# Last block of a convolution and attention kernel: left tile summed by TensorE, reciprocal in halves, checks on ScalarE, one more tile on GpSimd

## What was changed

In the last block GpSimd sums one tile more (tile 19; the list there has 8 entries instead of 7). The left tile is no longer added to the total by VectorE: TensorE sums it with a matmul against a matrix with a block of ones for each image, into the same PSUM columns, ahead of the matmuls for the total. The reciprocal is taken in two halves of 224 columns. GpSimd scales and adds y for the first half, VectorE for the second, and each half is stored by a DMA of its own. The two sums for the check of the last block become three ScalarE copies with accumulated sums, of the total, of the left tile and of the reciprocals. GpSimd makes the block matrix at the start. The added names of semaphores are left out below.

```diff
@@ -65,7 +65,8 @@
 SAMPLE = 64
 MARGIN = 52.0
 
-SUMMED = 3 * ALL
+SUMMED = 3 * ALL + 1
+HALF = BP // 2
 SLOTS = 10
 STACKS = BLOCKS
 PE_CONV = 1
@@ -119,7 +120,7 @@
     if a <= BLOCKS:
         return [1, 5, 9, 13, 17]
 
-    return [1, 4, 7, 10, 13, 16, 19, 21] if a < LAST else [1, 3, 6, 8, 11, 13, 16]
+    return [1, 4, 7, 10, 13, 16, 19, 21] if a < LAST else [1, 3, 6, 8, 11, 13, 16, 19]
 
 
 def join_at(a):
@@ -164,7 +165,7 @@
             d = self.dve[a, FULL - 1]
             if a == LAST:
                 self.joined[a] = self.dve[a, join_at(a)] + 1
-            d += 2
+            d += 2 * (a < LAST)
             self.dve[a, FULL] = d
             if 0 < a < LAST:
                 d += 1
@@ -194,6 +195,7 @@
         self.ident = sb("ident", [128, 128])
         self.ident_b = sb("ident_b", [128, 128], BF16)
         self.ones = sb("ones", [128, CH])
+        self.block_ones = sb("block_ones", [128, 2 * CH])
         self.warm = sb("warm", [128, 1])
         self.taps = sb("taps", [128, 9])
         self.diag = sb("diag", [128, len(TAPS), 128])
@@ -396,11 +398,20 @@
                     turn_denominators(a)
                 sp.wait_ge(s["out_made"], a + 1)
                 lo = (a % BLOCKS) * BP
+                if a == LAST:
+
+                    for h in range(2):
+                        if h:
+                            sp.wait_ge(s["half_made"], 1)
+                        cols = slice(HALF * h, HALF * h + HALF)
+                        sp.dma_start(out[a // BLOCKS, :, lo + HALF * h:lo + HALF * h + HALF],
+                                     mem.out_block[:, a % 2, cols]).then_inc(s[f"out_stored_{a % 2}"], 16)
+                    continue
                 sp.dma_start(out[a // BLOCKS, :, lo:lo + BP], mem.out_block[:, a % 2, :])\
                     .then_inc(s[f"out_stored_{a % 2}"], 16)
 
             for k in range(2):
-                sp.wait_ge(s[f"out_stored_{k}"], 16 * len(range(k, ALL, 2)))
+                sp.wait_ge(s[f"out_stored_{k}"], 16 * (len(range(k, ALL, 2)) + (k == LAST % 2)))
 
         @block.tensor
         def _(pe):
@@ -529,10 +540,15 @@
 
             def denominators(a):
 
+                if a == LAST:
+
+                    if first:
+                        pe.wait_ge(s["blocks_set"], 3)
+                    pe.matmul(mem.den_of(a)[:, 0:BP], mem.block_ones[:, :], mem.p_left[:, :], start=True, stop=False)
                 pe.wait_ge(s["dve_sums"], SUMS.total[a])
                 for i in range(2):
                     mm = pe.matmul(mem.den_of(a)[CH * i:CH * i + CH, 0:BP], mem.ones[:, :], mem.total[:, i, :],
-                                   start=True, stop=True)
+                                   start=(a < LAST), stop=True)
                 mm.then_inc(s["den_done"], 1)
 
             def unit(u):
@@ -758,6 +774,16 @@
                 if first and extra_in(a, m) is not None:
                     keep_extra(extra_in(a, m), u)
             keep_o(LAST)
+            if first:
+
+                act.wait_ge(s["dve_sums"], SUMS.total[LAST])
+                act.activation(mem.acc_even[:, :, :], mem.total[:, :, :], ACT.Copy, scale=256.0,
+                               accum_out=mem.sums[:, LAST:ALL]).then_inc(s["checked"], 1)
+                act.activation(mem.acc_odd[:, 0, :], mem.p_left[:, :], ACT.Copy, scale=256.0,
+                               accum_out=mem.sums[:, 3 * ALL:SUMMED]).then_inc(s["checked"], 1)
+                act.wait_ge(s["inverted"], ALL + 1)
+                act.activation(mem.acc_odd[:, 1, :], mem.rden[:, :], ACT.Copy,
+                               accum_out=mem.sums[:, 2 * ALL + LAST:3 * ALL]).then_inc(s["checked"], 1)
 
         @block.vector
         def _(dve):
@@ -884,8 +910,6 @@
                         add_left(a, mem.acc_ps)
                         dve.wait_ge(s["den_done"], a)
                         add_pool_sum(a, mem.total[:, :, :])
-                    else:
-                        add_left(a, mem.total)
                     return
                 if m not in mine or m == mine[0]:
                     return
@@ -912,7 +936,9 @@
                 if a == LAST:
                     dve.wait_ge(s["den_done"], a + 1)
                     dve.wait_ge(s["scaled"], a)
-                    dve.reciprocal(mem.rden[:, :], mem.den_of(a)[:, 0:BP]).then_inc(s["inverted"], 1)
+                    for h in range(2):
+                        cols = slice(HALF * h, HALF * h + HALF)
+                        dve.reciprocal(mem.rden[:, cols], mem.den_of(a)[:, cols]).then_inc(s["inverted"], 1)
                     return
                 dve.wait_ge(s["den_in"], 16 * (a + 1))
                 after(dve, s["rden_out"], 16 * a)
@@ -928,22 +954,24 @@
 
                 dve.tensor_reduce(mem.sums[:, n:n + 1], row, AX_X, ALU.add).then_inc(s["summed"], 1)
 
-            def scale_last():
-
-                dve.wait_ge(s["inverted"], ALL)
+            def finish_last():
+
+                cols = slice(HALF, BP)
+                dve.wait_ge(s["inverted"], ALL + 1)
                 dve.wait_ge(s["o_copied"], ALL)
                 dve.wait_ge(s["out_made"], LAST)
-                dve.tensor_tensor(mem.scaled[:, :], mem.o[:, LAST % 2, :], mem.rden[:, :], ALU.mult)\
-                    .then_inc(s["scaled"], 1)
+                dve.tensor_tensor(mem.scaled[:, cols], mem.o[:, LAST % 2, cols], mem.rden[:, cols], ALU.mult)\
+                    .then_inc(s["half_scaled"], 1)
+                dve.wait_ge(s["half_scaled"], 1)
+                dve.wait_ge(s[f"out_stored_{LAST % 2}"], 16 * (LAST // 2))
+                dve.tensor_tensor(mem.out_block[:, LAST % 2, cols], mem.scaled[:, cols],
+                                  mem.y[:, LAST * BP + HALF:ALL * BP], ALU.add).then_inc(s["half_made"], 1)
 
             def judge():
 
-                sum_up(LAST, mem.den_of(LAST)[:, 0:BP])
-                dve.wait_ge(s["out_made"], ALL)
-                sum_up(2 * ALL + LAST, mem.out_block[:, LAST % 2, :])
-
-                dve.wait_ge(s["summed"], 2 * ALL)
+                dve.wait_ge(s["summed"], 2 * LAST)
                 dve.wait_ge(s["o_copied"], ALL)
+                dve.wait_ge(s["checked"], 3)
                 dve.tensor_scalar(mem.finite[:, :], mem.sums[:, :], 0.0, 0.0, ALU.mult, ALU.is_equal)\
                     .then_inc(s["judged"], 1)
                 dve.wait_ge(s["counted"], 1)
@@ -998,12 +1026,7 @@
             for u in range(done, total_units):
                 unit(*divmod(u, UNITS))
             invert(LAST)
-            scale_last()
-
-            dve.wait_ge(s["scaled"], ALL)
-            dve.wait_ge(s[f"out_stored_{LAST % 2}"], 16 * (LAST // 2))
-            dve.tensor_tensor(mem.out_block[:, LAST % 2, :], mem.scaled[:, :], mem.y[:, block_cols(LAST)], ALU.add)\
-                .then_inc(s["out_made"], 1)
+            finish_last()
             if first:
                 judge()
 
@@ -1064,6 +1087,12 @@
                 pool.memset(mem.stack[:, :, 0, :, SHIFT0:KROWS], 1.0).then_inc(s["stack_set"], 1)
                 pool.memset(mem.f_sample[:, :, :], 0.0).then_inc(s["zeroed"], 1)
                 pool.memset(mem.f_left[:, :, :], 0.0).then_inc(s["zeroed"], 1)
+                pool.memset(mem.block_ones[:, :], 0.0).then_inc(s["blocks_set"], 1)
+                pool.wait_ge(s["blocks_set"], 1)
+                for i in range(2):
+                    own = slice(CH * i, CH * i + CH)
+                    pool.memset(mem.block_ones[own, own], 1.0).then_inc(s["blocks_set"], 1)
+                pool.wait_ge(s["blocks_set"], 3)
                 for B in POOL_CONV[:4]:
                     for k in range(len(TAPS)):
                         convolve_tap(B, k, B >= BLOCKS)
@@ -1077,6 +1106,17 @@
                         for k in range(n * per, min((n + 1) * per, len(TAPS))):
                             convolve_tap(B, k, True)
                 finish(a - 1)
+
+            cols = slice(0, HALF)
+            pool.wait_ge(s["inverted"], ALL)
+            pool.wait_ge(s["o_copied"], ALL)
+            pool.wait_ge(s["out_made"], LAST)
+            pool.tensor_tensor(mem.scaled[:, cols], mem.o[:, LAST % 2, cols], mem.rden[:, cols], ALU.mult)\
+                .then_inc(s["scaled"], 1)
+            pool.wait_ge(s["scaled"], ALL)
+            pool.wait_ge(s[f"out_stored_{LAST % 2}"], 16 * (LAST // 2))
+            pool.tensor_tensor(mem.out_block[:, LAST % 2, cols], mem.scaled[:, cols],
+                               mem.y[:, LAST * BP:LAST * BP + HALF], ALU.add).then_inc(s["out_made"], 1)
 
 
 def exact_shift(nc, mem):
```

More of the change, by code:

```diff
@@ L341, in attention @@
                        x_names + " taps_loaded w_loaded gamma_loaded ident_cleared ident_set zeroed zeroed_stack "
-                       "stack_set consts_set diag_set conv_dve conv_pe conv_pool products y_by_act features_done "
+                       "blocks_set stack_set consts_set diag_set conv_dve conv_pe conv_pool products y_by_act features_done "
```

(2 more changed lines are left out.)

## What the kernel has to compute

```python
# x (32, 56, 56, 64) f32, kernel (3, 3, 64), kernel_f and kernel_g (64, 8), kernel_h (64, 64), gamma (1,)
mask = ones((3, 3, 1)).at[1, 1, 0].set(0.0)
x = conv(x, kernel * mask, SAME, feature_group_count=64) + x   # depthwise, 3 x 3
xf = x.reshape(32, 3136, 64)
f, g, h = xf @ kernel_f, xf @ kernel_g, xf @ kernel_h
s = einsum('bnc,bmc->bnm', g, f)
o = softmax(s, axis=-1) @ h
return gamma * o.reshape(x.shape) + x
```

## The kernel as it stood

| what | value |
|---|---|
| time, median of 3 runs | 511.15 us (504.72 to 557.15) |
| profiled execution: its own time, span of its slowest core | 504.16 us, 501.8 us |
| spans of the 8 cores, granted TensorE clock | 493.9 to 501.8 us, 0.957 to 0.979 |
| busy: TensorE, VectorE, ScalarE, GpSimd | 455.9, 387.1, 343.1, 321.3 us |
| last instruction that counts as busy (verdict, VectorE) | starts at 497.36 us, 0.14 us |
| GpSimd add of 128x896, product and sum of 128x448 | 2.09, 1.14, 1.14 us |
| ScalarE copy of 128x448 with a sum, and the read of the sum | 0.64, 0.19 us |
| VectorE product of 128x448 with the reciprocals | 0.62 us |
| GpSimd idle before its first convolution sum, at 9.57 us | 5.31 us |

### One profiled run, no edit

One profiled execution on the slowest core, in us unless ns is written; L12 is line 12 of the kernel. 1 busy time (PEld: TensorE's weight loads), 2 busy tenths in 40 slices (PEclk: granted clock), 3 DMA queues, 4 the chain that ended last, 5 costly groups with the idle time before them and its releaser, 6 DMA issues.

```text
span 501.8 us, 7462 instructions; the slowest of 8 cores (493.9 to 501.8 us)
## 1 busy us (share of the span) xinstructions
PE 455.9 (91%) x2516; PEld 155.0 (31%) x2516; DVE 387.1 (77%) x527; ACT 343.1 (68%) x457; POOL 321.3 (64%) x243
## 2 busy tenths in 40 slices
PE   7688677969999999999999999999999999999981
PEld 3443332312333233333333333232323223232320
DVE  6647789988877899787887867876867767777685
ACT  6477565737766777667775777777787777777760
POOL 4845599986774969949878133565565736556730
PEclk9869899989999999999999999999999999999995
DMA  7200000001001000010100100100010000001010
GB/s 191 101 2 1 1 1 1 0 2 38 2 1 37 1 21 18 3 38 1 29 10 2 37 1 2 39 20 20 3 37 2 19 21 21 18 2 37 2 38 22
DMA packets 9518, 10.52 MB, mean 21 GB/s; under 512 B 4842, under 2 KB 9220, under 8 KB 9348
## 3 DMA queue, kind: packets, MB, share of 16 engines
q1 hardware_dynamic: 9476, 10.00, 6.7%
HBM read 6.69 MB, written 3.30 MB: 20 GB/s over the span
## 4 chain that ended last, share of the span: by engine, by line
PE 69%; DVE 14%; issue 8%; ACT 7%; DMA 1%; DVEq 0%; SPq 0%; ACTq 0%
PE turn_ps L526 43%; PE s_ps L500 13%; DVE acc_ps L901 4%; ACT p L660 4%; PE turn_ps L330 2%; PE turn_ps L521 2%; PE turn_ps L534 2%; PE acc_ps L430 2%; DVE stack L789 2%; PE turn_ps L430 1%; DVE y L776 1%; PE turn_ps L415 1%; DVE total L839 1%; PE turn_ps L467 1%; ACT fg L699 1%
## 5 line engine op out<-in xcount | busy, mean ns | idle before, releaser
L660 ACT ACTIVATE p<-s_ps 128x896 f32<-128x896 f32 x336 | 292.3, 917 | 104.4 <-PE s_ps L500 103.0
L526 PE MATMUL turn_ps<-p,h 128*64 128x448 f32 x1344 | 295.9, 558 | 0.0
L901 DVE TENSOR_TENSOR acc_ps<-acc_ps,p 128x896 f32<-128x896 f32 x203 | 222.9, 1098 | 38.2 <-ACT p L660 27.0
L1041 POOL TENSOR_TENSOR acc_pool<-acc_pool,p 128x896 f32<-128x896 f32 x56 | 117.1, 2092 | 50.8 <-ACT p L660 50.0
L526 PEld LDWEIGHTS turn_ps<-p,h 128*64 128x64 f32 x1344 | 80.6, 136 | 130.0 <-issue 127.2
L500 PE MATMUL s_ps<-fg 51*128 51x448 bf16 x672 | 100.6, 358 | 8.2 <-ACT p L660 5.4
L1026 POOL TENSOR_TENSOR y<-y,tap_out 128x448 f32<-128x448 f32 x70 | 86.7, 1239 | 24.7 <-ACT tap_out L682 18.9
L500 PEld LDWEIGHTS s_ps<-fg 51*128 51x128 bf16 x672 | 24.1, 94 | 113.7 <-ACT p L660 70.2
L1041 POOL TENSOR_TENSOR acc_pool<-p 128x896 f32<-128x896 f32 x13 | 28.2, 2172 | 43.9 <-ACT p L660 43.9
L1021 POOL TENSOR_SCALAR tap_out<-x,taps 128x448 f32<-128x448 f32 x56 | 46.8, 835 | 0.0
L1048 POOL TENSOR_TENSOR scaled<-o,rden 128x448 f32<-128x448 f32 x13 | 14.8, 1140 | 34.4 <-DMA rden<-rden_hop 34.4
(11 more groups left out here) (85 smaller groups left out, 263.6 us busy)
## 6 DMA issues: line engine op xcount, KB each, us to landing
out<-out_block SPq DMA_DIRECT2D x14, 224.0 KB, 1.9
rden<-rden_hop SPq DMA_DIRECT2D x26, 112.0 KB, 2.8
x<-in_x SPq DMA_DIRECT2D x1, 1682.0 KB, 11.8
x<-in_x SPq DMA_DIRECT2D x6, 232.0 KB, 6.4
den_hop<-den SPq DMA_DIRECT2D x26, 1.8 KB
x<-in_x SPq DMA_DIRECT2D x1, 290.0 KB, 3.6
w<-in_w SPq DMA_DIRECT2D x1, 208.0 KB, 5.2
den_spread<-den_hop SPq DMA_DIRECT2D x13, 3.5 KB, 1.6
```

The source lines that it names most:

```text
L526: mm = pe.matmul(mem.o_of(a)[ch, 0:BP], mem.h[:, q, m, ch], mem.p[:, (a * FULL + m) % SLOTS, i, :], start=(m == 0), stop=False)
L660: act.activation(mem.p[:, n % SLOTS, :, :], mem.s_ps[:, u % 2, :, 0:BP], ACT.Exp)\
L901: dve.tensor_tensor(to, before, tile, ALU.add).then_inc(s["dve_sums"], 1)
L1041: pool.tensor_tensor(mem.acc_pool[:, :, :], before, tile, ALU.add).then_inc(s["pool_sums"], 1)
```

## Measured

Run time went down by 0.73%.

The changed kernel took 501.15 us (median of 6, 499.05 to 502.2), and the kernel before, on the same chip, 504.9 us. The ratio is 0.9927, 95% interval [0.9906, 0.9948]: 3.7 us faster, where 1.9 us were forecast, and 0.35 us under the low end of the forecast range. The 511.15 us that stood as the time of before was not typical: its medians in all later comparisons were 504.7 to 504.9 us. Ratios and counts of cores here leave out the executions in which the cores of one die ran at a lower clock and over 1% longer than those of the other.

What follows compares the result with a forecast made beforehand. TensorE was taken to bound the kernel over its 14 blocks, untouched; the change acts on the last 15 us. Gains of 1.2 + 0.5 + 0.2 = 1.9 us led to a predicted 506 us, range 501.5 to 511.5 us.

Steps and rivals of the forecast that it cites:

- the starting level: Time of the kernel before, from which the gain is taken: repeats of 504.2, 504.7 and 511.2 us were named.
- No change that counts: Whole kernel: the 1.9 us gain is 0.4%, less than repeats differ; near 506 us, within 2% at chance 0.96.
- Making the block of ones falls into GpSimd's idle time: Start of the kernel: GpSimd makes the block matrix while idle; no term in the sum was given to it.
- TensorE's sums start 1.2 us earlier: Last block: sums over the total start at 488.98 instead of 490.17 us, behind a 1.02 us left-tile matmul; 1.2 us gained.
- The tile moved from VectorE to GpSimd: Last block: VectorE's total ends earlier, near 488.1 us, limited by the last exponentials, so VectorE is off the path.
- Halves of the reciprocal and of the passes, and a smaller last store: Behind the reciprocal: half passes of 0.35 us instead of 0.62 gain 0.5 us; the smaller last store gains 0.2 us.
- That GpSimd's half fits under the second half of the reciprocal: Kernel's end: GpSimd's two passes of about 0.6 us fit under the second reciprocal of about 1.5 us.
- That GpSimd's and VectorE's passes might stretch each other: Kernel's end: GpSimd's passes beside VectorE's stretch both; one of two ways to about 513 us.
- The store and not the check for finite values sets the end: Kernel's end: the check gains 2.5 us through ScalarE's copies, and the store remains what ends last.
- The forecast way to slower: Slowest core granted a lower clock, or passes stretching each other: about 513 us; slower by over 2% at chance 0.02.

## Afterwards

### Why the prediction was right about the end and wrong about the total

**The main cause.** The kernel became 3.7 us faster for two reasons of unequal kind. The one that the change was about is the end: from the last values matmul to the end of the span it takes 12.88 us instead of 15.20 us in the mean of the cores, 2.3 us less, and 1.5 us of that come with the left tile's sum on TensorE alone. The other is the start: with nothing but the making of the block matrix added to the kernel before, a matrix that nobody read there, the time was 0.9965 of before, interval [0.9951, 0.9979], and 0.9953 [0.9936, 0.9969] with the matrix in another place of the memory. That is 1.8 and 2.4 us at 504.9 us. The end's 2.3 us and the smaller of these make 4.1 us, within the 2.6 to 4.7 us that the interval of the whole change allows.

**What the miss is made of.** 506 us were forecast, 4.85 us above the 501.15 us measured. About 3.0 us of that are the starting level: 506 us and the forecast gain of 1.9 us put the kernel before at 507.9 us, and it took 504.9 us. 0.4 us are the end, which gave 2.3 us and not 1.9 us. The remaining 1.4 us or so come from the start, where the prediction had nothing. Two steps failed, then: the level in size, and the effect of the work at the start, which was put at nothing. "No change that counts" failed with them: the interval of the ratio, 0.9906 to 0.9948, is clear of 1.

**"Making the block of ones falls into GpSimd's idle time": the step of the mechanism that failed.** The memsets did fall into idle time, 4.2 to 4.8 us of a wait that lasts until about 9 us. The prediction took from this that they have no effect, and that missed the 1.8 to 2.4 us which the matrix gives by itself, about as much as the prediction had for everything else. The effect appears at 50 us. Without the matrix GpSimd's second convolution add of that stretch starts 0.08 us after the product it waits for, and just ahead of a VectorE add over two tiles in the on-chip memory, which then takes 2.02 instead of 1.08 us. With the matrix GpSimd starts 0.35 us after the product, VectorE is first, and takes 1.08 us. All 48 profiled cores with the matrix at the start show the latter, all 40 without it, or with it made only at 85 us, the former.

What comes of it depends on the core: 22 of the 48 and 19 of the 40 had a short wait of TensorE behind these adds, 1.77 to 2.04 us, in either case. On the others the wait was 3.40 to 3.41 us with the matrix and 4.34 to 4.35 us without, the mean granted clock from 55 to 65 us 0.81 and 0.61, and the last values matmul started at 484.0 and 486.1 us in the mean. On a pair of cores whose clock had gone the same way until then, the granted clock from 55 to 65 us rose with the shorter wait from 0.51 to 0.85, and the last values matmul began 1.3 us earlier (484.20 against 485.46 us). At a clock of 0.5 TensorE runs at 1.2 GHz instead of 2.4, and its four matmuls over a key tile took 1.76 instead of 0.97 us there. Since the kernel's time is that of the slowest of 8 cores, what counts is how often a core gets the long low stretch: over 501.5 us took 130 of 432 cores of before, 104 of 352 cores of the four kernels that stayed at 1.000 to 1.0008, and 1 of 96 cores with the matrix and nothing else. In the mean of all cores the matrix is worth less, 0.8 and 1.4 us. The chain from the order of the two adds to the time is read from these traces; no run changed that order and nothing else.

The Trainium skill, page "SBUF — State Buffer", section "Who interferes with whom", says that a VectorE instruction with two inputs in the on-chip memory contends with a GpSimd instruction that reads it, that such contention is an exclusive lock, and that issue order decides who is blocked. By that rule the trace agrees: the add over the same sizes took 1.08 us when it began 0.08 us ahead of GpSimd's and 2.02 us when it began 0.19 us behind it, and GpSimd's add, the second with the matrix, then took 1.99 us where the add before it took 1.13 us.

What stays open is why this one GpSimd instruction starts 0.27 us later. It is not GpSimd's time at the start (three bare memsets over the same 0.5 us: ratio 1.0005), not the numbers of the semaphores (1.0008), not the place of the tensors (1.000), and not having these instructions in the program (the same ones at 85 us: 1.0005). What is left is the waits themselves and the number of GpSimd instructions ahead of that add, which three memsets and the waits between them raise by more than three bare memsets do: the traces have 60 records of GpSimd ahead of it in the kernel before, 63 with the bare memsets and 64 with the matrix. A delay that hangs on the exact count is only a guess; no run with other counts was made. The Trainium skill, page "Runtime: NRT & Kernel Launch", section "Instruction fetch mechanics", says that engines fetch their instructions in blocks of 256 and that crossing a border is mostly hidden. No run here shows whether this delay is such a crossing.

**TensorE's sums start 1.2 us earlier: right mechanism, 1.5 us measured.** Before, the matmuls over the total waited for VectorE to add the left tile; the prediction had TensorE sum that tile instead, and gave this matmul 1.02 us behind the last values matmul's 1.02 us. Back to back the two took 1.70 us, not 2.04 us (486.29 to 487.99): in the trace each one's shown end lies behind the start of the next (487.31 against 487.15), so their durations don't add. With this part alone, and the block matrix, the stretch to the end fell from 15.20 to 13.70 us, and the kernel took 0.9934 of before. This is most of the end's gain.

**The tile moved from VectorE to GpSimd: right, and nearly worthless.** VectorE was forecast to be off the path once the left tile had gone, and it was: with the tile back on VectorE, and all else as changed, the stretch from the last values matmul to the end was 12.96 against 12.88 us. TensorE's own matmul over the left tile covers what VectorE needs.

**Halves of the reciprocal and of the passes, and a smaller last store: 0.7 us forecast, 0.6 us measured.** On the slowest cores the half passes gave 0.45 us (forecast 0.5), and the time from the output to the end of the span fell by 0.17 us (forecast 0.2; a store lands after 1.7 instead of 1.9 us). That GpSimd's half fits under the second half of the reciprocal held: it was ready 0.8 us ahead of VectorE's. That GpSimd's and VectorE's passes might stretch each other was not put to the test, as they ran one after the other: GpSimd's ended at 492.04 us and VectorE's began at 492.02.

**The store and not the check for finite values sets the end: right for the changed kernel.** There the last store lands at about 494.5 us, 0.8 us behind the verdict's end. The check gained 3.15 us, more than forecast (2.5 us), and the end did not follow it. But in the kernel before the two were nearly level: the store left at 495.50 and landed after 1.9 us, at 497.4, and the verdict ended at 497.50. With the checks back on VectorE the verdict came 1.16 us later, about 0.3 us behind the store, and the stretch grew by 0.2 us in the one execution there is. So ScalarE's three copies save about that 0.2 us.

**The starting level: wrong by 3.0 us.** The prediction named three executions of the kernel before, at 504.2, 504.7 and 511.2 us. The 511.2 us did not come back in the later comparisons. From 504.9 us the forecast gain of 1.9 us gives 503.0 us; of the 1.85 us from there to the measured 501.15 us, 0.4 us are the end and the rest the start. That rest, about 1.4 us, is less than the 1.8 and 2.4 us of the matrix alone: it lies in the interval of the first (1.1 to 2.5 us) and just under that of the second (1.6 to 3.2 us), and the interval of the whole change (2.6 to 4.7 us) leaves room for either.

**The forecast way to slower did not come.** It was a lower granted clock on the slowest core, or stretched passes of GpSimd and VectorE. The clock did matter, the other way: on the cores with a long wait at 50 us its mean from 55 to 65 us was 0.81 with the block matrix made at the start, and 0.61 without.

### What to carry to other kernels

Measure the end from an event that both kernels share, core by core: the eight cores agreed within 1 us on that stretch, where their spans scatter by 8 us. If such a sum does not reach the measured time, do not call the rest chance: put each added instruction alone into the old kernel, also those in idle time. And when a chain goes through adds of VectorE and GpSimd that start within 0.3 us of each other, the order in which they happen to start is part of the schedule; if one of them is on the path, try to fix the order with a wait rather than leave it to a few instructions at the start. No run here tried that.

### What was not expected of the hardware

- A GpSimd instruction 45 us down the stream started about 0.35 instead of 0.08 us after its releaser, on every core of every kernel with three memsets and their waits added at 4 us, and on none of the others.
- Two adds that collide do not share evenly: VectorE's takes 1.08 us as the first and 2.01 to 2.03 us as the second, GpSimd's 1.24 to 1.27 us as the first and 1.98 to 2.00 us as the second. So 0.27 us of delay on one engine shifted the other by 0.94 us.
- The granted clock amplifies it: TensorE waited 0.9 us less, and of the 10 us from 55 to 65 us the two cores compared spent 3.0 instead of 9.8 us at the low level (worked out from the mean clock, 0.85 against 0.51, with 0.5 as the low level). The last values matmul began 1.3 us earlier.
